# Laying the gathers before and the routing behind linear attention into its loop, with three VectorE jobs moved to ScalarE

### Which function is being tuned?

```python
x = x + 0.5 * _L0_ffn_ref(_layernorm(x), gate_w, gate_b, w1, b1, w2, b2)      # experts
x = x + _L0_attn_ref(_layernorm(x), qkv_w, qkv_b, out_w, out_b)               # linear attention
x = x + 0.5 * _L0_ffn_ref(_layernorm(x), gate_w, gate_b, w1, b1, w2, b2)      # experts again
...
# _L0_ffn_ref
top_w, top_i = jax.lax.top_k(softmax(xt @ gate_w + gate_b), 2)
pos = cumsum(one_hot(top_i))[...] - 1        # place of each token in its expert's rows, over all tokens
xe = zeros((E, C, D)).at[flat_e, pos_d].add(x_rep, mode='drop')
ye = gelu(xe @ w1 + b1) @ w2 + b2
y = (ye[flat_e, minimum(pos, C - 1)] * valid * w).sum(over the two)
# _L0_attn_ref
q_prime, k_prime = elu(q) + 1.0, elu(k) + 1.0
context = q_prime . cumsum(k_prime v^T);  norm = q_prime . cumsum(k_prime)
return (context / (norm + EPS)) @ out_w + out_b
```

### What does the change do?

`moe_combine`, the layer norm behind it and the second call of `moe_route` are gone as stages. Their work goes into `linear_attention`: gathers and combination run eight tiles ahead of the step, norms are made group by group, and the routing of a group follows its output by one to two groups. The routing's steps stand in a class `Router`, used by the first `moe_route` too, where they do the same as before; in attention its PSUM tiles are those of the feature projection (`pF`), and it has two buffers of normalised rows instead of four. The loop over groups is unrolled. On ScalarE instead of VectorE run: the lower part of the feature map (as a Relu of the negated value), the split of q by head parity, and the copy of the transposed keys. Cut to its core, blank lines left out:

```diff
+class GroupNorm:
...
+    def power(self, pool, g):
+        ts = tiles_of(g)
+        pool.wait_ge(self.moments, 7 * (g + 1))
+        self.nc.gpsimd.tensor_tensor(self.rstd[:, ts], self.var[:, ts], self.neg_half[:, ts], ALU.pow
+                                     ).then_inc(self.rstd_ready, 1)
...
+class Router:
...
+    def normalise(self, dve, g):
+        nc, r, mean, rstd = self.nc, g % self.SOURCES, self.norm.mean, self.norm.rstd
+        dve.wait_ge(self.norm.rstd_ready, g + 1)
+        if g >= self.SOURCES:
+            dve.wait_ge(self.scattered[r], sw_landed(g // self.SOURCES - 1, 2 * GT))
+        for j in range(GT):
+            t = GT * g + j
+            nc.vector.tensor_scalar(self.xn[r][:, j:j + 1, :], self.x_res[:, t:t + 1, :], mean[:, t:t + 1],
+                                    rstd[:, t:t + 1], ALU.subtract, ALU.mult).then_inc(self.xn_ready, 1)
+    def pick(self, dve, g):
...
+        dve.wait_ge(self.logits_in_psum, g + 1)
+        link(nc.vector.tensor_tensor(logits[:], self.pL[g % self.BANKS], spread(self.gb[:], 1, GT), ALU.add))
+        for k, src in ((0, logits), (1, work2)):
+            link(nc.vector.reduce_max(best[:, k, :], src[:], AX.X))
+            link(nc.vector.tensor_tensor(equal[:], src[:], spread(best[:, k, :], 2, E), ALU.is_equal))
+            link(nc.vector.tensor_tensor(work[:], equal[:], rev, ALU.mult))
+            link(nc.vector.reduce_max(rank[:, k, :], work[:], AX.X))
+            link(nc.vector.tensor_tensor(hot[:, k], rev, spread(rank[:, k, :], 2, E), ALU.is_equal))
+            if k == 0:
+                link(nc.vector.scalar_tensor_tensor(out=work2[:], in0=hot[:, 0], scalar=-1e38, in1=src[:],
+                                                    op0=ALU.mult, op1=ALU.add))
...
+            t = GT * g + j
+            ins = nc.vector.tensor_tensor(self.before[:, t + 1, :], self.before[:, t, :], picked[:, j, :], ALU.add)
+            if j < GT - 1:
+                link(ins)
+        ins.then_inc(self.picked_ready, 1)
+        dve.wait_ge(self.picked_ready, g + 1)
+    def put(self, dve, g):
...
+        dve.wait_ge(self.counts_in_psum, g + 1)
+        order(nc.vector.tensor_tensor(here[:], self.hot[p][:], spread(self.pC[g % self.BANKS], 1, 2), ALU.mult))
+        order(nc.vector.reduce_sum(place[:], here[:], AX.X))
...
+    def transposes(self, pe, g):
+        nc = self.nc
+        pe.wait_ge(self.xn_ready, GT * (g + 1))
+        if g >= self.BANKS:
+            pe.wait_ge(self.xnT_ready, g - self.BANKS + 1)
...
+    def scatter(self, pool, t):
+        g, j = divmod(t, GT)
+        pool.wait_ge(self.rows_ready, g + 1)
+        for k in range(2):
+            pool.indirect_dma_start(
+                out=self.xe, out_offset=bass.IndirectOffsetOnAxis(ap=self.scatter_row[:, t, k:k + 1], axis=0),
+                in_=self.xn[g % self.SOURCES][:, j, :], in_offset=None).then_inc(self.scattered[g % self.SOURCES], 16)
...
@@ linear_attention @@
+        got = [ph.sb(f"got{r}", [P, 2, D]) for r in range(RING)]
+        gathered, combined, stats_done = ph.pool_dma_sems("gathered", RING), ph.sem("combined"), ph.sem("stats_done")
+        mean_after, rstd_after = ph.sb("mean_after", [P, NT]), ph.sb("rstd_after", [P, NT])
+        norm = GroupNorm(nc, ph, "norm", NT, stats, mean, rstd, cst["neg_half"])
+        norm_after = GroupNorm(nc, ph, "norm_after", NT, stats, mean_after, rstd_after, cst["neg_half"])
+        router = Router(nc, ph, NT, E, C, x_res, norm_after, cst, xe, gather_row, weight, 2, [pF[:]],
+                        *([pF[:, b, 0:GT * E].rearrange("p (t e) -> p t e", e=E)] for b in range(2)))
...
-            for j in range(GT):
-                step(0, 0, j, before=(j >= 1), second=(j >= 2))
-            for j in range(GT):
-                step(1, 1, j)
-            with eng.Fori(1, G // 2 - 1) as i:
-                for p in range(2):
-                    for j in range(GT):
-                        step(2 * i + p, p, j)
-            for j in range(GT):
-                step(G - 2, 0, j)
-            for j in range(GT):
-                step(G - 1, 1, j, following=False)
+            for c in range(NT):
+                step(c // GT, c // GT % 2, c % GT, before=(c >= 1), second=(c >= 2), following=(c // GT < G - 1))
             step(G, 0, 0, main=False, following=False)
             step(G, 0, 1, main=False, before=False, following=False)
...
+                if g >= 3:
+                    pe.wait_ge(router.rows_ready, g - 2)
...
+            def route(g, when):
+                if when == (3, "mid") and g >= 1:
+                    pe.wait_ge(f_ready, after(NM * min(g + 1, G - 1) + NM - 1))
+                    router.transposes(pe, g - 1)
+                if when == (3, "end") and g >= 1:
+                    router.logits_of(pe, g - 1)
+                if when == (0, "mid") and g >= 2:
+                    router.counts(pe, g - 2)
...
+            router.transposes(pe, G - 1)
+            router.logits_of(pe, G - 1)
+            router.counts(pe, G - 1)
...
+                act.wait_ge(f_in_psum, after(NM * g + m))
+                act.wait_ge(f_ready, after(NM * g + m - 2))
+                nc.scalar.activation(low[m % 2][:], pF[:, m % 2, :], ACT.Relu, scale=-1.0, bias=b_neg[:, m:m + 1]
+                                     ).then_inc(low_ready, 1)
                 act.wait_ge(low_ready, after(NM * g + m))
-                nc.scalar.activation(low[m % 2][:], low[m % 2][:], ACT.Exp).then_inc(exp_ready, 1)
+                nc.scalar.activation(low[m % 2][:], low[m % 2][:], ACT.Exp, scale=-1.0).then_inc(exp_ready, 1)
+            def split_heads(g, p, k):
+                act.wait_ge(f_ready, after(NM * g + k))
+                for odd in range(2):
+                    nc.scalar.activation(q_of[p][:, k, odd, :], qk[p][:, k, :], ACT.Copy,
+                                         scale=cst["parity"][:, odd:odd + 1]).then_inc(q_split, 1)
+            def copy_keys(c, b):
+                act.wait_ge(vk_ready, after(c))
+                act.wait_ge(u_in_psum, after(c - 2))
+                nc.scalar.activation(kt[b][:], pV[:, D:2 * D], ACT.Copy).then_inc(kt_ready, 1)
...
+                if j == 3 and g >= 1:
+                    router.copy_xnT(act, g - 1)
+                if j == 0 and g >= 2:
+                    router.ratio_of(act, g - 2)
...
+            def gather(t):
+                if t >= RING:
+                    pool.wait_ge(combined, 2 * (t - RING) + 2)
+                for k in range(2):
+                    pool.indirect_dma_start(
+                        out=got[t % RING][:, k, :], out_offset=None, in_=ye,
+                        in_offset=bass.IndirectOffsetOnAxis(ap=gather_row[:, t, k:k + 1], axis=0)
+                    ).then_inc(gathered[t % RING], 16)
+            def step(c):
+                g, j = divmod(c, GT)
+                if c >= 9:
+                    router.scatter(pool, c - 9)
+                if c + RING < NT:
+                    gather(c + RING)
+                if j == 3 and g + 2 < G:
+                    norm.power(pool, g + 2)
+                if j == 2 and g >= 1:
+                    norm_after.power(pool, g - 1)
+                if 2 <= c:
+                    pool.wait_ge(y_read, after(c - 2))
+                    nc.gpsimd.tensor_tensor(x_res[:, c - 2:c - 1, :], x_res[:, c - 2:c - 1, :], spread(y[:], 1, 1), ALU.add
+                                            ).then_inc(y_added, 1)
+            for t in range(GT + 2):
+                gather(t)
+            norm.power(pool, 0)
+            for t in range(GT + 2, RING):
+                gather(t)
+            norm.power(pool, 1)
+            for c in range(NT + 2):
+                step(c)
+            norm_after.power(pool, G - 1)
+            for t in range(NT + 2 - 9, NT):
+                router.scatter(pool, t)
+            router.all_scattered(pool)
         @block.vector
         def _(dve):
-            for s in (x_split, xn_ready, low_ready, f_ready, q_split, vk_ready, s_ready, state_step, denom_step, o_step, y_read):
+            router.begin(dve)
...
+            def combine(t):
+                dve.wait_ge(gathered[t % RING], sw_landed(t // RING, 2))
+                for k in range(2):
+                    if k:
+                        dve.wait_ge(combined, 2 * t + 1)
+                    nc.vector.scalar_tensor_tensor(
+                        out=x_res[:, t:t + 1, :], in0=got[t % RING][:, k:k + 1, :], scalar=weight[:, t, k:k + 1],
+                        in1=x_res[:, t:t + 1, :], op0=ALU.mult, op1=ALU.add).then_inc(combined, 1)
+                dve.wait_ge(combined, 2 * t + 2)
+                taken(t)
...
-            def lower_part(g, m):
-                dve.wait_ge(f_in_psum, after(NM * g + m))
-                dve.wait_ge(f_ready, after(NM * g + m - 2))
-                nc.vector.tensor_scalar(low[m % 2][:], pF[:, m % 2, :], b_cols[:, m:m + 1], 0.0,
-                                        ALU.add, ALU.min).then_inc(low_ready, 1)
...
```

(198 more changed lines are left out.)

269 lines of the change are left out of this document (119 added, 150 removed).

### What does the profiler show before the change?

The page is one execution under the profiler, slowest core; times in us unless marked ns, Lnnn a source line. Parts: engine busy times, 40 slices in busy tenths (PEclk is TensorE's granted clock), DMA queues, the critical chain, the costliest instruction groups (busy, mean ns, idle before and its releaser), DMA issues. The chain is left out here.

```text
span 3676.6 us, 62797 instructions
## 1 busy us (share of the span) xinstructions
PE 2896.3 (79%) x21631; PEld 2110.9 (57%) x21631; DVE 2649.2 (72%) x4819; ACT 1659.8 (45%) x1678; POOL 1836.4 (50%) x1054
## 2 busy tenths in 40 slices
PE   4499999519999549999974996678778778777499
PEld 4399999506666449999963982123223223223398
DVE  7577777547766657777757656688888888878565
ACT  1133232101111113333322227999998999998032
POOL 4433333450000443333345008999999999998100
PEclk9999999758988569999976998899999989999699
DMA  5445455220000145555543000020321312303300
GB/s 202 138 168 175 167 172 170 88 73 1 1 0 1 48 136 168 175 167 175 167 118 87 3 0 29 1 64 18 70 47 36 70 24 53 75 7 74 90 24 23
DMA packets 241193, 303.67 MB, mean 83 GB/s; under 512 B 99013, under 2 KB 203753, under 8 KB 234985
## 3 DMA queue, kind: packets, MB, share of 16 engines
q1 hardware_dynamic: 214972, 246.06, 22.8%
q0 software_dynamic: 19456, 53.77, 4.3%
q10 hardware_dynamic: 6576, 1.37, 0.2%
HBM read 224.57 MB, written 72.37 MB: 81 GB/s over the span
## 5 line engine op out<-in xcount | busy, mean ns | idle before, releaser
L2136 POOL TENSOR_TENSOR window_pair<-window_feat 128x1056 f32<-128x1056 f32 x512 | 1118.0, 2236 | 46.9 <-PE window_pW L2003 34.6
L2091 ACT ACTIVATE window_pair<-window_pair,tables_offset 128x2048 f32<-128x2048 f32 x512 | 996.6, 1998 | 42.6 <-POOL window_pair L2136 23.8
L2003 PE MATMUL window_pW<-window_pair,tables_reduce 128*32 128x512 f32 x4096 | 567.3, 636 | 194.1 <-ACT window_pair L2091 178.6
L2196 DVE TENSOR_TENSOR window_pair<-window_feat,window_pB 128x992 f32<-128x992 f32 x512 | 600.7, 1182 | 62.2 <-PE window_pW L2003 61.3
L73 POOL TENSOR_TENSOR moe_experts_w2l<-moe_experts_w2s,moe_experts_w2h 128x2048 fp32r<-128x2048 f32 x64 | 295.2, 4613 | 607.9 <-DVE moe_experts_w2h L68 607.9
L80 PE MATMUL moe_experts_pY<-moe_experts_w2h,moe_experts_hTh 128*128 128x256 f32 (+1 forms) x1536 | 441.6, 287 | 24.4 <-DVE moe_experts_yo L691 24.3
L639 ACT ACTIVATE moe_experts_h<-moe_experts_pH,moe_experts_b1T 128x308 f32<-128x308 f32 x512 | 256.8, 518 | 445.4 <-PE moe_experts_pH L82 413.8
L82 PE MATMUL moe_experts_pY<-moe_experts_w2h,moe_experts_hTl 128*128 128x256 f32 (+1 forms) x1536 | 432.1, 281 | 0.0
L81 PE MATMUL moe_experts_pY<-moe_experts_w2l,moe_experts_hTh 128*128 128x256 f32 (+1 forms) x1536 | 431.7, 281 | 0.0
L68 DVE CAST moe_experts_hTh<-moe_experts_h 128x308 fp32r<-128x308 f32 x512 | 199.4, 390 | 243.0 <-ACT moe_experts_h L639 243.0
L2003 PEld LDWEIGHTS window_pW<-window_pair,tables_reduce 128*32 128x32 f32 x4096 | 91.0, 112 | 416.2 <-ACT window_pair L2091 278.3
(11 more groups left out here) (297 smaller groups left out, 5728.6 us busy)
## 6 DMA issues: line engine op xcount, KB each, us to landing
moe_experts_w1s<-in_L_ffn_w_dram SPq DMA_DIRECT2D x64, 1024.0 KB, 5.0
moe_experts_w2s<-in_L_ffn_w_dram SPq DMA_DIRECT2D x64, 1024.0 KB, 5.4
window_wide<-window_band SPq DMA_DIRECT2D x64, 512.0 KB, 6.2
moe_experts_xr<-xe SPq DMA_DIRECT2D x64, 256.0 KB
ye<-moe_experts_yo POOLq DMA_DIRECT2D x64, 256.0 KB, 5.3
window_band<-window_prob SPq DMA_DIRECT2D x32, 512.0 KB, 4.8
xe<-moe_route_zeros SPq DMA_DIRECT2D x9, 1024.0 KB, 16.3
moe_experts_b2s<-in_L_ffn_b_dram SPq DMA_DIRECT2D x64, 128.0 KB, 5.0
```

What stands on the lines that cost most here:

```text
L2003: last = nc.tensor.matmul(pW[q * FT:(q + 1) * FT, b, :], wt["reduce"][:, k].rearrange("p two h k -> p (two h k)"), pair[st % RING][:, q, : ...
L2091: nc.scalar.activation(pair[st % RING][:], pair[st % RING][:], ACT.Gelu, bias=wt["offset"][:, st:st + 1]).then_inc(s["gelu_ready"], 1)
L2136: nc.gpsimd.tensor_tensor(pair[st % RING][:, :, DVE_TOKENS:GW], feat[p][:, :, st + 1 + DVE_TOKENS:st + 1 + GW], feat[p][:, :, W + DVE_TOKE ...
L2196: nc.vector.tensor_tensor(pair[st % RING][:, :, 0:DVE_TOKENS].rearrange("p (b q) t -> p b q t", q=HALF), feat[p][:, :, st + 1:st + 1 + DVE ...
```

### How long did it take before?

| | |
|---|---|
| median of three runs | 3681.19 us (3672.45 to 3684.29) |
| profiled execution, its own time | 3678.22 us |
| its span in the profile | 3676.6 us, mean granted TensorE clock 0.904 |
| TensorE matmul busy | 2896.3 us (79%) |
| VectorE busy | 2649.2 us (72%) |
| ScalarE busy | 1659.8 us (45%) |
| GpSimd busy | 1836.4 us (50%) |

### Faster or slower?

Faster: a run takes 3.5% less time than it did.

The kernel after takes 3548.88 us (median of 4; 3546.54 to 3549.68) against 3676.98 us of before in the same comparison: ratio 0.9649, 95% interval 0.9631 to 0.9667, so 128 us faster. The time lies inside the predicted range, 4 us above its lower end; the sum had said 85 us.

What follows compares the result with a forecast made beforehand. Attention was taken as bound by TensorE, the outer stages by GpSimd's indirect DMAs and the latency of VectorE's chains. The terms -167 + 26 + 56 sum to -85 us, giving 3596 us, between 3545 and 3650 us.

Steps and rivals of the forecast that it cites:

- The stages that leave the path: First combination with its norm ahead of attention and second routing behind it: laid under attention, together 167 us leave the path.
- the gathers' price: Ahead of attention: two gathers of about 1.3 us per tile, four tiles, 11 us; with norm and start, some 82 go.
- an estimate for the last group: Behind attention: the last group's norm, routing and scatters of seven or so tiles remain, estimated 40 us, so 85 go.
- GpSimd's 64 and 64 indirect transfers: Inside attention: GpSimd's added 64 and 72 us of work fit in its idle time.
- TensorE's added matmuls: Inside attention: the routing's matmuls, 51 us at half clock, take about 26 us at full clock.
- The standing of TensorE behind the chains: First step of each group in attention: scores queue behind VectorE's pick and put; TensorE stands 7 us per group, 56 us.
- VectorE's 340 us of work against some 440 us of attention: Inside attention: VectorE's busy time rises from 271 to about 340 of some 440 us, not yet its limit on average.
- The three jobs on ScalarE: Inside attention: 0.742, 0.480 and 0.416 us each, 32 times, take some 52 us off VectorE over eight groups.
- The way to the other side: Inside attention: 12 us stops per group plus 10 us from half clock; 202 us given back, about 3716 us; slower 0.04.

### Why was the prediction right in sign and range and 43 us off in its sum?

The main cause of the gain: two stages that TensorE spent idle or at half clock, the first combination ahead of attention and the second routing behind it, left the path. The head ahead of attention's first scores fell from 125.3 to 44.0 us and the tail behind its last from 141.8 to 56.3 us, -166.8 us together, while the middle, from attention's first scores to its last, grew by 38.5 us. The runs confirm both halves: with the routing as a stage of its own again the kernel took 3587.9 us (39 more), with the combination and its norm apart 3627.4 us (78.5 more). The Trainium skill, Perfetto Trace Analysis, section Optimization Strategy, advises to interleave regimes in which different engines are the most contended; this case agrees, with -128 us.

**The stages that leave the path (forecast -167 us): right.** The head was forecast from the gathers' price, the tail by an estimate for the last group. The rows gave -81.3 and -85.5, against -82 and -85. GpSimd's 64 and 64 indirect transfers did fit in its idle time: VectorE waited 0.3 us for gathered rows.

**TensorE's added matmuls (forecast +26 us): too small, as the clock was left out.** The routing's matmuls in the middle are busy 24.1 us (11.2 logits, 7.6 transposes, 5.3 counts), as forecast. But from the kernel with the routing apart to the kernel after TensorE's busy time went from 334.7 to 367.9 us, +33.2: the other 9 us are old matmuls at a lower granted clock (0.91 instead of 0.95).

**The standing of TensorE behind the chains (forecast +56 us): this term was mis-sized, it measured +18.8.** The mechanism was right, that VectorE's unbroken chains in the first step of a group stop TensorE. In a steady group that step lasted 18.8 us on VectorE, which worked for 15.4 of them (forecast: some 18 us of work), and TensorE stopped behind it: with the selection of experts done twice, 19.1 us more work on VectorE made the stretch 20.6 us longer. The size was wrong for two reasons. Six groups have a selection inside attention, not eight, since the routing runs behind and the selections of the last two groups come after the last scores. And TensorE has queued work to do while VectorE selects: in 6.5 us of selection it was busy 3.9 us and waited 2.0 for the counts, then 2.2 for the scores. Its standing went from 11.3 us with the routing apart to 30.1. Beside this term the forecast set VectorE's 340 us of work against some 440 us of attention; by its own two terms that should have been 400 + 26 + 56 = 482 us, but the figure entered no term.

**The three jobs on ScalarE (forecast: only room on VectorE, 0 us on the path): this step failed.** The prediction counted them as 52 us off an engine that was not the limit, and left them out of the sum. Alone on the kernel before they made it 19.1 us faster and the middle 22.7 us shorter. VectorE was busy 249 of 359.5 us there and still held TensorE up: the split of q came late, behind other jobs in VectorE's order, and the first scores of a group waited for it, 9.0 us in seven groups. Behind six of these seven stops some 10 us at half clock follow, that is at 1.2 GHz instead of 2.4. With the jobs gone the stops did not go: TensorE then waited at the start of six of the seven groups 0.8 to 1.1 us for the masking of scores, instead of 1.2 to 1.3 us for the split, and its standing in the middle fell by only 3.9 us. But the half clock behind a stop then lasted 3.4 us in four groups and 6.9 in one, and did not come in two. TensorE's busy time fell from 348.3 to 329.5 us at the same number of matmuls but for two, and the mean clock rose from 0.90 to 0.96: most of the gain is clock. The stop was in the profile of before, as a wait of TensorE for `q_of` of 1.3 us at most; the prediction mentions neither it nor what came behind it. Inside the full change the jobs are worth 38.3 us: put back on VectorE, they made it 3587.2 us, with TensorE standing 44.0 instead of 30.1 us in the middle.

The Trainium skill, TensorE: Matmul & The Clock Gate, section What's actually happening, says that "the default state is throttled, and activity releases the throttle". The rows agree in kind: the half clock appears behind stops, of 1.2 to 1.3 us before and of 2.0 and 2.2 us after, and goes again while TensorE works without a break. What the clock costs: nearly the same matmuls took 348.3 us at 0.90 and 329.5 us at 0.96.

The middle then adds up as 359.5 - 22.7 (jobs) + 9.2 (combination) + 52.0 (routing) = 398.0 us, the last two by the kernel with the routing apart, at 346.0. The forecast had 82 for the last two, which measured 61.2, and 0 for the first: 20.8 and 22.7 us, together the 43 us by which the sum was off. The 9.2 us also hold the unrolling of the loop over groups, which was not tried by itself; with the routing inside, in unrolled kernels only, the combination costs 10.6.

**The way to the other side (stops of 12 us and a fall of the clock in every group, 3716 us): did not come.** In a steady group TensorE stood about 5 us, and the clock fell for some 11 us; but it had fallen for as long before the change, so against before that part was no new cost. The mean clock of the middle was 0.90 before and 0.91 after. Against the kernel with the routing apart, at 0.95, it was one: the 9 us of busy time named above. Moving the three jobs had given back clock that the routing then took again.

What stays open: which of the three jobs carries the gain, as they were moved together (that it is the split of q is read from the wait that went away with it); why the clock falls behind one stop of 1 us and not behind another, and why the half clock is so much shorter behind a stop of 1.1 us than behind one of 1.3, with less work on VectorE after it. With the jobs put back, 5.5 us of the longer profiled time lie behind the last scatter, in code that did not change.

### What carries over to other kernels?

Two serial stages that leave the main engine idle can be laid into a stage bound by it, and their price is not the busy time of the other engines: here 52 us for a routing (24 of its own matmuls, 9 of clock, 19 of standing behind its chains) that had taken a stage of 125 us, and 9 to 11 us for a combination of short steps. Before an engine that is idle a third of the time is called off the path, ask where in its order the main engine's next input is made: three jobs taken off such an engine gave 19 us here. When TensorE's busy time is compared between two kernels, put the granted clock beside it.

### What was not expected of the hardware?

Stops of TensorE of 1.2 to 1.3 us were followed by some 10 us at half clock in six of seven groups, though TensorE was busy throughout them (10.3 of 10.3 us in one). With less on VectorE the stops were 0.8 to 1.1 us and the half clock behind them 3.4 us in most groups, and TensorE's busy time was 18.8 us less. A fifth of a microsecond per stop went along with most of a gain of 22.7 us; that the length of the stop decides it is not shown. One microsecond of work added to VectorE at the point where TensorE already waits cost 1.08 us (20.6 for 19.1), though VectorE waited 71 us for TensorE in the same stretch: at that point VectorE's idle time elsewhere was no slack.
